# One squaring fewer in the eigenvalue of an eight-core graph network, and the vector's product ahead of the last layer norm

### Which function is being tuned?

```
def layernorm(x): return (x - mean(x)) / sqrt(var(x) + 1e-5)         # over the last axis
h = relu(layernorm(x));  x = x + L0(h, adj)    # graph conv, two batch norms over all graphs
h = relu(layernorm(x));  x = x + L1(h, adj)    # two graph convs, then LSTMs over windows of 1 to 4 nodes
h = relu(layernorm(x));  x = x + L2(h, adj):
    g = relu(h @ w1_loop + adj @ (h @ w1_neigh) + b1)
    g = relu(g @ w2_loop + adj @ (g @ w2_neigh) + b2)
    return (h + g) * 0.5
h = relu(layernorm(x));  x = x + L3(h, L=adj, adj):
    lam_max = eigvalsh(L)[-1] + 1e-8
    L_norm  = 2 * L / lam_max - I
    xp = L_norm @ h
    x1 = relu(layernorm(xp @ Wc + bc) * g1 + be1) + h
    q, k, v = x1 @ Wq, x1 @ Wk, x1 @ Wv                                # 4 heads of 32
    attn = softmax(where(adj > 0, q k^T / sqrt(32), -1e9))
    x2 = layernorm(x1 + (attn @ v) @ Wo + bo) * g2 + be2
    return layernorm(x2 + gelu(x2 @ W1 + b1) @ W2 + b2) * g3 + be3
```

### What does the change do?

The count of squarings goes from 11 to 10. The last four blocks, 40 to 43, are gone, with the group `E_LN3`. Blocks 36 to 39, the tenth squaring in the third layer, are now the last: all four are drained by ScalarE, with the row sums and the scale by the trace. The start vector's cast is issued on VectorE right behind the moments of graph 0, ahead of X of graph 1. On ScalarE the copy of `vec_row` stands ahead of the norm of graph 0 instead of behind it.

```diff
--- before.py
+++ after.py
@@ -21,7 +21,7 @@
 HEADS, HD = 4, 32
 EPS = 1e-5
 SCALE = 1.0 / (HD ** 0.5)
-SQUARINGS = 11
+SQUARINGS = 10
 
 
 COLS = {}
@@ -77,11 +77,11 @@
 
 
 
-E_BN1, E_BN2, E_LN1, E_LSTM, E_LN2, E_LN3 = (0, 4), (4, 8), (8, 16), (16, 28), (28, 40), (40, 44)
+E_BN1, E_BN2, E_LN1, E_LSTM, E_LN2 = (0, 4), (4, 8), (8, 16), (16, 28), (28, 40)
 NORMED = (4, 7, 9)
 LSTM_HALVES = [2, 2, 2, 0, 2, 2, 2, 1, 1, 2, 0, 2, 2, 0, 1, 1, 2, 0, 0, 0]
 assert sum(LSTM_HALVES) == 2 * (E_LSTM[1] - E_LSTM[0])
-BLOCKS_BY_ACT = [n for n in range(NT * SQUARINGS) if n >= E_LN3[0] or n % 2 == 0 and not E_LSTM[0] <= n < E_LSTM[1]]
+BLOCKS_BY_ACT = [n for n in range(NT * SQUARINGS) if n >= NT * (SQUARINGS - 1) or n % 2 == 0 and not E_LSTM[0] <= n < E_LSTM[1]]
 
 
 TILES = OWN * NT
@@ -466,7 +466,8 @@
                 act.wait_ge(e_scale, 2 * NORMED.index(s) + 2)
             act.wait_ge(e_done, n + 1)
             if s == SQUARINGS - 1:
-                a.activation(eig_dst(s)[:, r, :], bank(EIG[n % 2]), ACT.Copy, accum_out=row_sums[:, r:r + 1]).then_inc(e_act, 1)
+                a.activation(eig_dst(s)[:, r, :], bank(EIG[n % 2]), ACT.Copy, scale=norm_scale if s in NORMED else 1.0,
+                             accum_out=row_sums[:, r:r + 1]).then_inc(e_act, 1)
             else:
                 a.activation(eig_dst(s)[:, r, :], bank(EIG[n % 2]), ACT.Copy, scale=norm_scale if s in NORMED else 1.0).then_inc(e_act, 1)
 
@@ -687,17 +688,17 @@
                     for k in range(OWN):
                         act.wait_ge(f_z, k + 1)
                         a.activation(flat(zH[:, k]), bank(3 * k), ACT.Copy).then_inc(f_zh, 1)
-                    act_block(act, E_LN2[0] + 2 * NT)
+                    for r in range(2):
+                        act_block(act, E_LN2[0] + 2 * NT + r)
                     for k in range(OWN):
                         act.wait_ge(f_c2, k + 1)
                         a.activation(oF[:, k, :], bank(3 * k + 1), ACT.Relu, bias=col("L2_b2")).then_inc(f_o, 1)
-                    act_block(act, E_LN2[0] + 2 * NT + 2)
+                        act_block(act, E_LN2[0] + 2 * NT + 2 + k)
 
                 def heads():
-                    act_blocks(act, E_LN3)
-                    act_norm_relu(act, LN_L3, 0, 0, hn[:, 0])
                     act.wait_ge(e_vec, 1)
                     a.activation(vec_row, bank(EIG[1]), ACT.Copy).then_inc(e_row, 1)
+                    act_norm_relu(act, LN_L3, 0, 0, hn[:, 0])
                     act_norm_relu(act, LN_L3 + 1, 0, 1, hn[:, 1])
                     rows_T_kept(0)
                     act.wait_ge(e_row, 1)
@@ -1164,22 +1165,21 @@
                     for k in range(OWN):
                         dve.wait_ge(f_zh, k + 1)
                         v.tensor_tensor(flat(zL[:, k]), bank(3 * k), flat(zH[:, k].bitcast(F32)), ALU.subtract).then_inc(f_zl, 1)
-                        dve_block(dve, E_LN2[0] + NT + 3 + 2 * k)
                         if k == 0:
+                            dve_block(dve, E_LN2[0] + NT + 3)
                             dve_trace(dve, NORMED[2])
                             dve_scale(dve, NORMED[2])
-                    dve_block(dve, E_LN2[0] + 2 * NT + 3)
                     for k in range(OWN):
                         dve.wait_ge(rows_T, 2 * OWN + k + 1)
                         dve.wait_ge(f_half, k + 1)
                         v.scalar_tensor_tensor(X[:, k], bank_tiles(3 * k + 2), 0.5, X[:, k], ALU.mult, ALU.add).then_inc(x_ok, 1)
                         if k == 0:
                             own_moments(LN_L3, 0)
+                            dve.wait_ge(e_act, act_kept(NT * SQUARINGS))
+                            v.tensor_copy(start_vec[:], row_sums).then_inc(e_start, 1)
 
                 def laplacian():
                     own_moments(LN_L3, 1)
-                    dve.wait_ge(e_act, act_kept(E_LN3[1]))
-                    v.tensor_copy(start_vec[:], row_sums).then_inc(e_start, 1)
                     rows_split(2, 0)
                     vector_applied((0, 1))
                     rows_split(2, 1)
@@ -1528,7 +1528,6 @@
                     for k in range(OWN):
                         pe.wait_ge(f_o, k + 1)
                         transposes(bank_tiles(3 * k + 2), [oF[:, k, i * P:(i + 1) * P] for i in range(NT)]).then_inc(rows_T, 1)
-                    pe_blocks(pe, E_LN3)
 
                 def heads():
 
```

### What did one profiled run look like?

How to read it: one execution, slowest core, us unless ns; L and a number is a source line. 1 busy time by engine, 2 the same in 40 slices (tenths; PEclk the granted TensorE clock), 3 DMA queues, 4 the chain that set the end, 5 groups by cost and what they waited for, 6 DMA issues and landing times.

```text
span 345.3 us, 5052 instructions; the slowest of 8 cores (341.4 to 345.3 us)
## 1 busy us (share of the span) xinstructions
PE 313.5 (91%) x1689; PEld 224.7 (65%) x1689; DVE 218.1 (63%) x757; ACT 199.7 (58%) x425; POOL 85.9 (25%) x136
## 2 busy tenths in 40 slices
PE   8899999999889997999997999789998998999881
PEld 8766666666543344785576979656676876777651
DVE  0879876864668667322345464791328898699666
ACT  1658877574478854342644455553328349999840
POOL 0456776551000002100001010020002121085651
PEclk9999999999999999899999999999999999999997
DMA  7999100000000000000000000000000008700001
GB/s 178 313 327 345 51 2 2 0 2 0 0 0 0 2 2 0 0 2 0 0 0 0 2 1 2 0 1 2 0 0 1 2 12 180 176 2 2 3 1 61
DMA packets 4393, 14.43 MB, mean 42 GB/s; under 512 B 656, under 2 KB 1168, under 8 KB 3984
## 3 DMA queue, kind: packets, MB, share of 16 engines
q1 hardware_dynamic: 4368, 14.12, 14.4%
HBM read 10.45 MB, written 0.52 MB: 32 GB/s over the span
## 4 chain that ended last, share of the span: by engine, by line
PE 66%; ACT 13%; DVE 10%; DMA 4%; SPq 2%; issue 2%; POOL 2%; DVEq 0%; ACTq 0%; POOLq 0%
PE PS L1398 8%; PE PS L445 8%; PE PS L1454 8%; PE PS L1383 8%; PE PS L381 7%; PE PS L383 7%; PE PS L382 6%; ACT SM L749 4%; ACT PT L757 4%; PE PS L1467 3%; DMA X<-in_x 3%; SPq L536 2%; PE PS L389 2%; DVE ST L318 2%; PE PS L397 2%
## 5 line engine op out<-in xcount | busy, mean ns | idle before, releaser
L445 PE MATMUL PS<-powers 128*128 128x512 f32 x176 | 52.3, 425 | 8.6 <-DVE powers L502 4.0
L335 POOL TENSOR_TENSOR AFFINE<-VE,MHALF 128x4 f32<-128x4 f32 (+2 forms) x29 | 29.3, 1012 | 115.6 <-DVE NMEAN L327 113.9
L445 PEld LDWEIGHTS PS<-powers 128*128 128x128 f32 x176 | 31.3, 189 | 21.3 <-issue 5.4
L652 ACT ACTIVATE GA<-PS,GB 128x128 f32<-128x128 f32 (+3 forms) x72 | 27.3, 425 | 29.0 <-PE PS L1467 16.7
L381 PE MATMUL PS<-mats,hnL 128*128 128x512 f32 x88 | 41.0, 466 | 1.2 <-DVE hnL L920 1.2
L383 PE MATMUL PS<-mats,hnH 128*128 128x512 f32 x88 | 35.3, 401 | 0.0
L382 PE MATMUL PS<-mats,hnH 128*128 128x512 f32 x88 | 34.9, 396 | 0.0
L361 ACT ACTIVATE hn<-XR,AFFINE 128x128 f32<-128x128 f32 x56 | 23.1, 484 | 16.2 <-POOL AFFINE L348 16.2
L1383 PE MATMUL PS<-aggS,W 128*128 128x512 f32 x64 | 30.0, 593 | 0.0
L1398 PE MATMUL PS<-hr,W 128*128 128x512 f32 x64 | 28.8, 604 | 0.0
L618 ACT ACTIVATE hr<-H,AFF 128x512 f32<-128x512 f32 x32 | 24.2, 805 | 4.4 <-PE PS L1398 4.2
(11 more groups left out here) (252 smaller groups left out, 624.4 us busy)
## 6 DMA issues: line engine op xcount, KB each, us to landing
XR<-in_x SPq DMA_DIRECT2D x7, 512.0 KB, 17.4
W<-in_blocks SPq DMA_DIRECT2D x1, 3008.0 KB, 28.6
powers<-qk SPq DMA_DIRECT2D x12, 128.0 KB, 2.4
mats<-qk SPq DMA_DIRECT2D x12, 128.0 KB, 2.4
front<-in_front SPq DMA_DIRECT2D x1, 1112.5 KB, 7.7
adjN<-in_adjN SPq DMA_DIRECT2D x1, 1024.0 KB, 15.8
ROW<-in_rows SPq DMA_DIRECT2D x1, 704.0 KB, 21.0
X<-in_x SPq DMA_DIRECT2D x1, 512.0 KB, 10.5
```

Of the source, the lines that this page charges most:

```text
L335: g.tensor_tensor(ln_of(RSTD, j), ln_of(VE, j), MHALF[:, 0:LN_TILES[j]], ALU.pow).then_inc(ln_rstd, 1)
L445: last = t.matmul(bank(EIG[n % 2]), eig_src(s)[:, m, r * P:(r + 1) * P], eig_src(s)[:, m, :], start=m == 0, stop=m == NT - 1)
L652: a.activation(GA[:, k, gate, 0:width], gate_bank(k, n, gate), ACT.Tanh if gate == 2 else ACT.Sigmoid, bias=GB[:, 4 * (p - 1) + gate:4 * ( ...
```

### How fast was the old version?

| | before |
|---|---|
| time, median of 3 runs | 346.65 us (346.23 to 347.46) |
| the profiled execution | 347.12 us; span of its slowest core 345.3 us |
| spans of the 8 cores | 341.4 to 345.3 us |
| granted TensorE clock, mean of a core | 0.984 to 0.997 |
| TensorE matmuls busy | 313.5 us (91%) |
| VectorE, ScalarE, GpSimd busy | 218.1, 199.7, 85.9 us |
| eigenvalue products (L445) | 176 matmuls, 52.3 us busy |
| stretch 258 to 264 us | TensorE 4.88, VectorE 4.82, ScalarE 3.35, GpSimd 2.21 us busy of 6.00 |

### What was expected?

The prediction took one chain at the last layer norm's boundary to bound the kernel: the norm, gated by ScalarE's copy, starts at 262.35 instead of 263.30, so 346.65 - 0.95 = 345.7 us, range 344.9 to 347.3.

### What happened to the run time?

Change in run time: +0.31%.

| | before | after |
|---|---|---|
| time, median of 9 runs | 347.06 us | 347.94 us (347.43 to 348.15) |
| ratio after / before | | 1.0031, 95% interval 1.0019 to 1.0043 |
| the profiled execution | 347.12 us, slowest core's span 345.3 us | 348.15 us, slowest core's span 346.3 us |
| TensorE matmuls busy on that core | 313.5 us, 91% | 312.5 us, 90% |
| granted clock, mean of a core | 0.984 to 0.997 | 0.977 to 0.986 |

The kernel became slower, by 0.31% or about 1.1 us. A program on all cores now and then has a disturbed run (two of before's nine, at 380.19 and 384.69 us); the ratio leaves those out. Four blocks of TensorE work are gone (160 products at L445 for 176), and yet its busy time fell by only 1.0 us.

What follows compares the result with a forecast made beforehand.

Steps and rivals of the forecast that it cites:

- The gain's chain: Last layer norm's boundary: X from 258.05, moments to 260.35, vector's product to 261.75, copy to 262.35; norm 0.95 us earlier.
- the chain beneath them: Work the removed 4.08 us of products hid: X, moments, cast, vector's product and copy, which now gates the norm at 262.35.
- the two gaps were taken to leave the clock whole: TensorE at the boundary: two gaps of about 2.1 us, 1.2 us of work between, each alone too short for a fall.
- the way to a slower kernel: Clock falls at the boundary: twelve neighbour products, some 2.8 us, take up to twice that; about 348.3 us, one in six.
- the idle stretch at the kernel's end: End of the kernel: TensorE's clock falls within 3 us of idling, to 0.85 over the stretch; each gap is shorter.
- The order of copy and norm: ScalarE at the boundary: copy now ahead of norm gates it until 262.35; the experiments' rival blamed this order for lost time.

### Why was the prediction wrong?

The prediction was 345.7 us, 0.95 us faster; measured were 347.94 us, 1.1 us slower than the kernel before, beyond the range's upper end of 347.3 us.

**The main cause.** TensorE's granted clock fell to half at the boundary. The four removed blocks, 4.08 us of products, had filled TensorE's wait for the layer norm. Without them it idles for 2.02 us, works for 1.2 us on the vector's product (the one that gives the eigenvector), and idles for 2.22 us more. On every one of the eight cores the granted clock fell to 0.50 behind the first of these gaps, between 0.6 us after the start of the vector's product and 0.7 us after its end, and stayed there for 6.8 us; before the change it was 1.00 over the whole boundary on all of them. A granted clock of 1.00 and 0.50 are the two levels of 2.4 and 1.2 GHz. On the slowest core the transposes of the first norm went from 0.66 to 1.11 us, and eight of the twelve neighbour products behind them (those of the graph's rows with the matrix) from 0.23 to 0.43 us each: 2.12 us lost, against 1.07 us by which the norm's transposes came nearer to the end of the third layer. With sixteen idle products, eight in each of the two gaps, and nothing else changed, the clock stayed whole on all cores and the kernel took 345.44 us, 0.9972 of the kernel before (0.9953 to 0.9992) instead of 1.0031.

**The gain's chain was right.** The prediction followed the norm through X, the moments, the start vector's cast, the vector's product and ScalarE's copy, and had the norm start at 262.35; it started at 262.46. Counted from the third layer's last transposes, 4.74 us were foreseen and 4.62 measured. Of the 4.08 us that left TensorE it expected only 0.95 us to reach the end, since the chain beneath them would come to light. The kernel with the gaps filled shows that gain by itself: 0.28% of 346.59 us is 0.97 us, with an interval from 0.3 to 1.6 us, so the runs alone do not show how near the size was. The boundary's stretch, from the third layer's last transposes to the bias product of the fourth, is a sharper measure: it went from 11.24 to 10.16 us, 1.08 us less.

**The step that failed: the two gaps were taken to leave the clock whole.** The sum for 345.7 us has no loss to the clock in it, and the range ended at 347.3 us. The clock's fall was named as the way to a slower kernel, at one chance in six and outside the range, because each gap alone is shorter than the idle stretch at the kernel's end in which the clock was seen to fall. That took the gaps one by one, against the wrong yardstick. The tail isn't even one number: in the kernel before, the clock fell 2.7 us after TensorE's last product on the slowest core and 5.2 us after it on another. With the first gap alone filled, the clock still fell on four of eight cores; with the second alone filled, on three; with both open, on all eight, and for twice as long (6.8 us against 3.4). The trace of the kernel before held a nearer case: on its slowest core TensorE works on eigenvalue products until about 136.4 us, waits 1.84 us for VectorE, and some 1.5 us into the work behind it its products go from 0.39 to 0.63 us each. Two other cores fell behind the same gap, five did not. The timeline of the kernel before, TensorE on core 7:

```profile
133.34 3.04 PE L445 MATMUL PS<-powers 128*128 128x512 f32 x12
138.22 1.20 PE L445 MATMUL PS<-powers 128*128 128x512 f32 x4 [1.84 <-DVE powers L502]
139.26 0.39 PE L381 MATMUL PS<-mats,hnL 128*128 128x512 f32 x1
139.49 0.43 PE L382 MATMUL PS<-mats,hnH 128*128 128x512 f32 x1
139.72 0.62 PE L383 MATMUL PS<-mats,hnH 128*128 128x512 f32 x1
```

A gap of this size had already cost this kernel half its clock for 3.4 us; that row was the one to weigh. Shorter gaps had done it too where several lay close together: near 220 us in the same trace TensorE waits three times, 0.8 to 0.9 us each, within about 4.5 us, and the clock fell on six of the eight cores behind them. With the kernels that leave one gap open, this points to the gaps together as what had to be weighed. The Trainium skill, "TensorE: Matmul & The Clock Gate", section "HAM oscillation — how this bites in real kernels", tells of a kernel whose TensorE works about 2 us at a time between waits of about 3 to 5 us and starts every burst at the lower clock. The trace agrees in part: the 1.2 us of the vector's product did not save the clock either, but the waits around it were shorter, 2.02 and 2.22 us, and on every core the clock was still whole when it began.

**The price of the fall came out near in part by luck.** The slower way was put at 348.3 us, with up to 2.8 us lost in the twelve neighbour products, though 345.7 + 2.8 is 348.5. In these products 1.67 us were lost, since the clock was whole again for the last of them, and 0.45 us in the transposes ahead of them, which had no price: 2.12 us together. 345.7 + 2.12 = 347.8 us, against 347.94 measured.

**The order of copy and norm is not the cause.** With ScalarE's norm put ahead of its copy again, as in the kernel before, the norm's transposes came 0.45 us sooner, the clock fell on all eight cores as well, the boundary's stretch stayed as long on the slowest core (12.28 us against 12.29), and the kernel took 347.55 us, ratio 1.0023.

### What carries over to other kernels?

On TensorE, work that only fills a wait is not always free to remove: before it goes, list the idle gaps that it leaves, add them up over the whole boundary, and look in the trace for the shortest gap after which the clock fell, not only for the longest one. If the gaps can't be closed, put idle products there in its place. Where another gap stays open, size them to end before the wait does even at half clock, which was not tried here: eight of them took 1.95 us at the whole clock and up to 3.48 us where it fell on the way. A change on a shared boundary is judged on all cores, because the slowest sets the time and the clock fell on some and not on others with the same program.

### What did the runs show of the hardware that was not expected?

The time at half clock came in two sizes only: at this boundary it was 6.8 us on each of the eight cores of the kernel after and of the one with the norm ahead, and 3.4 us on each of the seven cores that fell in the two kernels with one gap filled. The falls near 140 and 222 us in the kernel before lasted 3.4 us each too. Which of the cores fall with one gap left differed without a difference in their programs; what decides it was not tried.

With both gaps filled the spread of the runs is wider (344.45 to 347.37 us) than after the change (347.43 to 348.15). Other places where the clock falls may add to it, which was not tested: in the profiled execution of before, the cores 0, 3 and 7 were at half clock for 3.4 us each between 138 and 144 us and had the three longest spans (344.2, 344.2 and 345.3 us), and with both gaps filled no core was there in the profiled execution, whose slowest core had a span of 342.3 us. So that profile's span is not the kernel's gain; the ratio of the runs, 0.9972, and the boundary's own stretch are.
